# A fused attention and MLP kernel on eight cores: the six down products of an earlier block stand between the twelve up products of a block

## The chip, the cores and the metric

The kernel runs on one Trainium2 chip with all of its 8 cores. Every core runs the same program on its own share of the tokens (256 of 2048) and reads the same weights; the cores exchange nothing. The metric is the device time of the slowest core in microseconds (us), as the median of several runs. Engine names are those of the profile: PE is the matmul engine (TensorE), PEld its weight loads, DVE the vector engine, ACT the scalar engine, POOL is GpSimd, SP issues the transfers.

## The reference

Layer norm of x, then a small attention over heads within each token and a gated MLP side by side, and both are added to x:

```python
xn = _layernorm(x, axis=-1)                 # x: 2 x 1024 x 512, float32
x = x + attention(xn, Wq, bq, Wk, bk, Wv, bv) + ffn(xn, w1, w1_scale, w3, w3_scale, w2, w2_scale)

# ffn: the weights carry one scale per block of 128 x 128
g = xn @ (w1 * w1_scale).T                  # gate, 512 -> 1792
u = xn @ (w3 * w3_scale).T                  # up,   512 -> 1792
y = (silu(g) * u) @ (w2 * w2_scale).T       # down, 1792 -> 512
```

The MLP is nearly all of the work. All is float32.

## The kernel before

Each core holds 256 tokens. The 1792 inner columns of the MLP are cut into 14 blocks of 128 (`NBLK`, numbered 0 to 13; `LAST` is 13). To keep float32 accuracy, each operand is split into a high part and a rest ("hi" and "lo"), and every product is made three times: hi by hi, lo by hi, hi by lo.

For a block n the matmul engine makes
- the **gate**: 12 products of 256 columns into `ps_g` (three parts times four pieces of the 512 input columns), weights `gu_hi` and `gu_lo`, moving data `xT_hi` and `xT_lo`;
- the **up**: 12 products of the same kind into `ps_u`;
- the **down**: 6 products of 512 columns into `ps_y`, three for each half of the tokens (hi by hi, then `h_lo` by `dn_hi`, then `h_hi` by `dn_lo`). Here the hidden values `h_hi` and `h_lo` are what is loaded as weights, and the down matrix is what moves.

The other engines prepare and follow. Around one block n: when the gate is done (`g_done`), ACT computes `silu` into `gate` (L443). When the up is done (`u_done`), DVE multiplies the two in place in `ps_u` (`hidden_product`, L628), ACT copies this to `h_hi` (`hidden_hi`, L449) and DVE takes the rest `h_lo` (`hidden_lo`, L634). The weights are scaled on DVE (L616, L621) or ACT (L423), their hi part is made on ACT (gate and up L408, down L433), their lo part on POOL (gate and up L509, in the first blocks L529 and L534; down L514).

Each engine's order is written out by hand, and each runs strictly through its own list; semaphores say what must be done first. On PE the order is gate(1), up(1), and then for n from 2 to 13: gate(n), up(n), down(n-2). So a block's down comes two blocks late, and stands as one run of six behind the up (`DOWN_AT`, L50, and the loop at L354). Between blocks 3 and 4 stand the 24 products of keys, values and queries (L257). At the end, behind down(11), `last_downs` (L334) makes down(12) and down(13): first three products of each for the first half of the tokens, then twelve products of 256 columns in `ps_kv` and `ps_scale` for the second. It waits for `h_hi` of block 13 at its fourth product, and for `h_lo` of block 13 at its fifth.

Three waits matter below: a down waits for `hhi_done` and `dn_hi_done` ahead of its first product, for `hlo_done` ahead of its second and for `dn_lo_done` ahead of its third. An up waits for `hlo_done` of two blocks earlier, since `ps_u` has two halves. POOL's list in the first blocks is one row of seven subtractions and more, with `dn_lo` of block 0 behind the lo parts of block 2.

Of the kernel before, what the change touches and what calls it, by code (L numbers as in the profile page):

```python
# [13 lines left out]
P = 128  # L14
EPS = 1e-5
WARM_UP = 10
GATE, UP, DOWN = 0, 1, 2


def fused_block(nc: bass.Bass, x, constants, wq, wkv_all, gates, ups, gu_all, dn_all, out):  # L20
# [25 lines left out]
    DN_AT = {n: [n - 1] for n in range(4, NBLK - 2)} | {NBLK - 2: [NBLK - 3, NBLK - 2], LAST: [LAST]}  # L46
    DN_SCALE_AT = {EXP_STEP - 1: [EXP_STEP - 1], NBLK - 3: [LAST]}
    DN_SCALED_BY_DVE = [0, 1, EXP_STEP - 1, LAST]

    DOWN_AT = {n: [n - 2] for n in range(2, NBLK)}  # L50


    LN_STEPS = ["stats0", "moments0", "less_mean0", "stats1", "moments1", "variance", "inverse", "guess", "newton", "rstd"]

# [9 lines left out]
    def gu_count(n, m):  # L64

        return 2 * n + m + 1 if n < BY_MATRIX else BY_MATRIX + n + 1
# [8 lines left out]
    def hi_count(n, m):  # L75

        return gu_count(n, m) - len(FIRST)

    with ExitStack() as ctx:
# [133 lines left out]
        def _(pe):  # L213
# [75 lines left out]
                            last.then_inc(done, 1)  # L289
                low_weights(UP, ps_u, True).then_inc(u_done, 1)  # L290

            def gate_up(n):
                for m, ps_m, done, freed in ((GATE, ps_g, g_done, silu_done), (UP, ps_u, u_done, hlo_done)):
                    if n >= 2:
                        pe.wait_ge(freed, n - 1)
                    if (n, m) in FIRST:
                        pe.wait_ge(first_hi_done, FIRST.index((n, m)) + 1)
                    else:
                        pe.wait_ge(gu_hi_done, hi_count(n, m))
                    parts = [(kb, w, xt) for w, xt in ((gu_hi, xT_hi), (gu_hi, xT_lo), (gu_lo, xT_hi))  # L300
                             for kb in range(KB)]
                    for i, (kb, w, xt) in enumerate(parts):
                        if i == 2 * KB:
                            pe.wait_ge(gu_lo_done, gu_count(n, m))
                        last = pe.matmul(ps_m[:, n % 2, 0:T], w[:, n % GU_RING, m, kb * P:(kb + 1) * P], xt[:, kb, :],  # L305
                                         start=(i == 0), stop=(i == len(parts) - 1))
                    last.then_inc(done, 1)

            def down_parts(n):
                hi, lo = h_hi[:, n % H_RING], h_lo[:, n % H_RING]  # L310
                w_hi, w_lo = dn_hi[:, n % DN_RING], dn_lo[:, n % DN_RING]
                return [(hi, w_hi), (lo, w_hi), (hi, w_lo)]

            def down_tile(n, t, to, cols=slice(0, E), first=False, final=False):
                for i, (h, w) in enumerate(down_parts(n)):
                    if i == 1:
                        pe.wait_ge(hlo_done, n + 1)
                    if i == 2:
                        pe.wait_ge(dn_lo_done, n + 1)
                    last = pe.matmul(to, h[:, t * P:(t + 1) * P], w[:, cols], start=first and i == 0,  # L320
                                     stop=final and i == 2)
                return last

            def wait_down(n):
                pe.wait_ge(dn_hi_done, n + 1)
                pe.wait_ge(hhi_done, n + 1)

            def down(n):
                wait_down(n)
                for t in range(TILES):  # L330
                    last = down_tile(n, t, ps_y[:, t], first=n == 0, final=n == LAST - 2 and t == 1)
                last.then_inc(y_done, 1)

            def last_downs():  # L334

# [15 lines left out]
            for half in range(2):  # L351
                transpose_half(half)
            first_gate_up()
            for n in range(1, NBLK):  # L354
                gate_up(n)
                for earlier in DOWN_AT.get(n, []):
                    down(earlier)
                if n == 3:
                    keys_values_queries(0)

                    pe.wait_ge(silu_done, n + 1)
                    keys_values_queries(1)
                if n == 4:
                    pe.wait_ge(kv_moved, TILES)
# [458 lines left out]
```

## Time and profile before

| | |
|---|---|
| median of 3 runs | 85.43 us (85.37 to 85.44) |
| the profiled execution, its own time | 85.17 us |
| its span, first to last instruction, slowest core (core 3) | 83.4 us |
| spans of the 8 cores | 82.9 to 83.4 us |
| PE busy | 78.2 us, 94% of the span |
| weight loads (PEld) busy | 70.9 us, 85% |
| DVE, ACT, POOL busy | 79%, 65%, 67% |

The profiled execution took 85.17 us, 1.8 us more than its span (what lies ahead of the first and behind the last instruction), and 0.26 us less than the median of the runs. The table says that PE is hardly ever idle, but matmuls are pipelined, so a busy PE need not be one at its peak. What a product costs is read from the distance between the starts of two neighbours, and not from its duration.

### The profile page before, as it was taken

What the parts mean: (1) busy time and instruction counts of PE and PEld (TensorE: products, weight loads), DVE (VectorE), ACT (ScalarE), POOL (GpSimd) and SP (SyncE); (2) the same over time, 40 slices, a digit from 0 to 9 for tenths busy, and PEclk for the clock granted to TensorE, in tenths of its full rate; (3) what the DMA queues carried; (4) which work ended last, traced back from release to release, by engine and by line L of the source; (5) the groups of instructions that cost most, each with busy time, mean ns of one, the idle gap of its engine ahead of it and who ended that gap; (6) DMA issues with size and microseconds to landing.
All of it is one profiled execution on the core that took longest, in us unless ns stands there. A gap on an engine that the chain in (4) does not pass through costs nothing.

```text
span 83.4 us, 1378 instructions; the slowest of 8 cores (82.9 to 83.4 us)
## 1 busy us (share of the span) xinstructions
PE 78.2 (94%) x472; PEld 70.9 (85%) x472; DVE 65.6 (79%) x92; ACT 54.2 (65%) x118; POOL 56.2 (67%) x41
## 2 busy tenths in 40 slices
PE   2997899999999999999999999999999999999970
PEld 0354699998989999998989999898999989898860
DVE  2098999945996879988979799999999796715460
ACT  1646899886088609569393957999694876974000
POOL 4000679999979990894949689773979769498000
PEclk9999999988888888888888888888888888888888
DMA  1899899999899999999971000000000000000024
GB/s 30 249 200 282 299 337 299 329 322 375 297 345 358 362 318 260 340 375 330 297 247 65 1 0 0 0 8 0 0 0 0 0 0 0 0 0 8 0 109 143
DMA packets 5342, 13.72 MB, mean 165 GB/s; under 512 B 596, under 2 KB 852, under 8 KB 5208
## 3 DMA queue, kind: packets, MB, share of 16 engines
q1 hardware_dynamic: 5328, 13.63, 50.9%
q8 instruction: 4, 0.07, 0.3%
q14 instruction: 2, 0.02, 0.1%
q10 hardware_dynamic: 8, 0.01, 0.1%
HBM read 13.12 MB, written 0.52 MB: 164 GB/s over the span
## 4 chain that ended last, share of the span: by engine, by line
PE 87%; DVE 4%; DMA 4%; issue 1%; ACT 1%; DVEq 0%
PE ps_g L305 25%; PE ps_u L305 25%; PE ps_y L320 25%; DMA acc<-x 4%; PE ps_kv L257 3%; PE ps_g L257 3%; PE ps_g L271 1%; PE ps_scale L320 1%; PE ps_kv L320 1%; DVE stats L558 1%; PE ps_g L277 1%; PE ps_y L226 1%; DVE stats L564 1%; ACT xT_hi L394 1%; PE ps_u L286 1%
## 5 line engine op out<-in xcount | busy, mean ns | idle before, releaser
L514 POOL TENSOR_TENSOR dn_lo<-w_raw,dn_hi 128x512 fp32r<-128x512 f32 x14 | 19.4, 1392 | 10.5 <-ACT dn_hi L433 10.5
L509 POOL TENSOR_TENSOR gu_lo<-w_raw,gu_hi 128x1024 fp32r<-128x1024 f32 x10 | 23.9, 2392 | 1.6 <-ACT gu_hi L408 1.6
L443 ACT ACTIVATE gate<-ps_g 128x256 f32<-128x256 f32 x14 | 5.4, 383 | 12.5 <-PE ps_g L305 12.4
L423 ACT ACTIVATE w_raw<-w_raw,scale 128x128 f32<-128x128 f32 x40 | 12.9, 400 | 0.0
L616 DVE TENSOR_TENSOR w_raw<-w_raw,ps_scale 128x1024 f32<-128x1024 f32 x10 | 12.1, 1212 | 0.0
L320 PE MATMUL ps_y<-dn_hi,h_lo 128*128 128x512 f32 x26 | 11.3, 435 | 0.0
L320 PE MATMUL ps_y<-dn_hi,h_hi 128*128 128x512 f32 x26 | 11.3, 434 | 0.0
L320 PE MATMUL ps_y<-dn_lo,h_hi 128*128 128x512 f32 x26 | 11.2, 432 | 0.0
L408 ACT CAST gu_hi<-w_raw 128x1024 fp32r<-128x1024 f32 x10 | 10.5, 1048 | 0.2 <-DVE w_raw L616 0.2
L305 PEld LDWEIGHTS ps_g<-xT_hi,gu_hi 128*128 128x128 f32 x52 | 8.8, 214 | 0.9
L305 PE MATMUL ps_g<-xT_hi,gu_lo 128*128 128x256 f32 x52 | 9.2, 304 | 0.0
L628 DVE TENSOR_TENSOR ps_u<-gate,ps_u 128x256 f32<-128x256 f32 x14 | 6.0, 425 | 4.1 <-PE ps_u L305 4.1
L305 PE MATMUL ps_u<-xT_lo,gu_hi 128*128 128x256 f32 x52 | 9.1, 302 | 0.0
L305 PE MATMUL ps_u<-xT_hi,gu_hi 128*128 128x256 f32 x52 | 9.1, 302 | 0.0
L305 PE MATMUL ps_u<-xT_hi,gu_lo 128*128 128x256 f32 x52 | 9.1, 302 | 0.0
L305 PE MATMUL ps_g<-xT_lo,gu_hi 128*128 128x256 f32 x52 | 9.1, 302 | 0.0
L305 PE MATMUL ps_g<-xT_hi,gu_hi 128*128 128x256 f32 x52 | 9.0, 300 | 0.0
L433 ACT CAST dn_hi<-w_raw 128x512 fp32r<-128x512 f32 x14 | 8.7, 624 | 0.3
L634 DVE TENSOR_TENSOR h_lo<-ps_u,h_hi 128x256 fp32r<-128x256 f32 x14 | 5.8, 417 | 3.8 <-ACT h_hi L449 3.7
L305 PEld LDWEIGHTS ps_g<-xT_hi,gu_lo 128*128 128x128 f32 x52 | 8.0, 217 | 0.1
L305 PEld LDWEIGHTS ps_u<-xT_hi,gu_hi 128*128 128x128 f32 x52 | 8.0, 217 | 0.0
L305 PEld LDWEIGHTS ps_u<-xT_lo,gu_hi 128*128 128x128 f32 x52 | 8.0, 217 | 0.0
(121 smaller groups left out, 149.0 us busy)
## 6 DMA issues: line engine op xcount, KB each, us to landing
w_raw<-gu_all SPq DMA_DIRECT2D x12, 512.0 KB, 16.0
w_raw<-dn_all SPq DMA_DIRECT2D x14, 256.0 KB, 15.5
wq_raw<-wq SPq DMA_DIRECT2D x1, 1024.0 KB, 13.2
acc<-x SPq DMA_DIRECT2D x2, 256.0 KB, 3.3
w_raw<-gates SPq DMA_DIRECT2D x2, 256.0 KB, 6.3
w_raw<-ups SPq DMA_DIRECT2D x2, 256.0 KB, 6.9
wkv<-wkv_all SPq DMA_DIRECT2D x1, 512.0 KB, 10.4
out<-acc SPq DMA_DIRECT2D x1, 256.0 KB, 2.3
```

The lines of the kernel that those rows point to most:

```text
L257: last = pe.matmul(to, a[:, kb, cols], w[:, kb].rearrange("p m n -> p (m n)"), start=i == 0, stop=(i == len(parts) - 1))
L305: last = pe.matmul(ps_m[:, n % 2, 0:T], w[:, n % GU_RING, m, kb * P:(kb + 1) * P], xt[:, kb, :], start=(i == 0), stop=(i == len(parts) - 1))
L320: last = pe.matmul(to, h[:, t * P:(t + 1) * P], w[:, cols], start=first and i == 0, stop=final and i == 2)
L408: nc.scalar.copy(gu_hi[:, n % GU_RING], w_raw[:, n, GATE:UP + 1]).then_inc(gu_hi_done, 1)
L423: last = nc.scalar.mul(w, w, scale[:, n, s:s + 1])
L433: nc.scalar.copy(dn_hi[:, n % DN_RING], w_raw[:, n, DOWN]).then_inc(dn_hi_done, 1)
L443: nc.scalar.activation(gate[:, n % H_RING], ps_g[:, n % 2, 0:T], ACT.Silu).then_inc(silu_done, 1)
L509: nc.gpsimd.tensor_tensor(gu_lo[:, n % GU_RING], w_raw[:, n, GATE:UP + 1], gu_hi[:, n % GU_RING].bitcast(F32), ALU.subtract).then_inc(gu_l ...
L514: nc.gpsimd.tensor_tensor(dn_lo[:, n % DN_RING], w_raw[:, n, DOWN], dn_hi[:, n % DN_RING].bitcast(F32), ALU.subtract).then_inc(dn_lo_done, 1)
L616: nc.vector.tensor_tensor(w, w, scale_operand(scale_ps[:, n], 0, 2 * KB), ALU.mult).then_inc(gu_scaled, 1)
L628: nc.vector.tensor_tensor(up, gate[:, n % H_RING], up, ALU.mult).then_inc(prod_done, 1)
L634: nc.vector.tensor_tensor(h_lo[:, n % H_RING], ps_u[:, n % 2, 0:T], h_hi[:, n % H_RING].bitcast(F32), ALU.subtract).then_inc(hlo_done, 1)
```

## The change

The six products of down(n-2) no longer stand behind up(n) as one run. One of them stands behind every second product of up(n): up, up, down, up, up, down, and so on, six times. This holds for every n from 2 to 13; gate(n), the keys, values and queries, and `last_downs` stay as they are. The functions `down_parts`, `down_tile` and `wait_down` are only moved ahead of `gate_up` and are left out here.

```diff
-    DOWN_AT = {n: [n - 2] for n in range(2, NBLK)}
...
-            def gate_up(n):
+            def gate_up(n, woven=None):
...
                         last = pe.matmul(ps_m[:, n % 2, 0:T], w[:, n % GU_RING, m, kb * P:(kb + 1) * P], xt[:, kb, :],
                                          start=(i == 0), stop=(i == len(parts) - 1))
+                        if m == UP and woven is not None and i % 2 == 1:
+                            down_product(woven, i // 2)
                     last.then_inc(done, 1)
...
-            def down(n):
-                wait_down(n)
-                for t in range(TILES):
-                    last = down_tile(n, t, ps_y[:, t], first=n == 0, final=n == LAST - 2 and t == 1)
-                last.then_inc(y_done, 1)
+            def down_product(n, i):
+                t, part = divmod(i, 3)
+                if i == 0:
+                    wait_down(n)
+                if part == 1:
+                    pe.wait_ge(hlo_done, n + 1)
+                if part == 2:
+                    pe.wait_ge(dn_lo_done, n + 1)
+                h, w = down_parts(n)[part]
+                last = pe.matmul(ps_y[:, t], h[:, t * P:(t + 1) * P], w, start=n == 0 and part == 0,
+                                 stop=n == LAST - 2 and i == 5)
+                if i == 5:
+                    last.then_inc(y_done, 1)
...
-            for n in range(1, NBLK):
-                gate_up(n)
-                for earlier in DOWN_AT.get(n, []):
-                    down(earlier)
+            gate_up(1)
+            for n in range(2, NBLK):
+                gate_up(n, woven=n - 2)
```

PE's list at block 2, the first place, where up(2) and down(0) stand. Before:

```order
L305 MATMUL ps_u<-xT_hi,gu_hi 128x256 [waits gu_hi_done,hlo_done]
L305 MATMUL ps_u<-xT_hi,gu_hi 128x256 x3
L305 MATMUL ps_u<-xT_lo,gu_hi 128x256 x4
L305 MATMUL ps_u<-xT_hi,gu_lo 128x256 [waits gu_lo_done]
L305 MATMUL ps_u<-xT_hi,gu_lo 128x256 x3
L320 MATMUL ps_y<-dn_hi,h_hi 128x512 [waits hhi_done,dn_hi_done]
L320 MATMUL ps_y<-dn_hi,h_lo 128x512 [waits hlo_done]
L320 MATMUL ps_y<-dn_lo,h_hi 128x512 [waits dn_lo_done]
```

PE's list at the same place after the change:

```order
L322 MATMUL ps_u<-xT_hi,gu_hi 128x256 [waits gu_hi_done,hlo_done]
L322 MATMUL ps_u<-xT_hi,gu_hi 128x256
L338 MATMUL ps_y<-dn_hi,h_hi 128x512 [waits hhi_done,dn_hi_done]
L322 MATMUL ps_u<-xT_hi,gu_hi 128x256 x2
L338 MATMUL ps_y<-dn_hi,h_lo 128x512 [waits hlo_done]
L322 MATMUL ps_u<-xT_lo,gu_hi 128x256 x2
L338 MATMUL ps_y<-dn_lo,h_hi 128x512 [waits dn_lo_done]
L322 MATMUL ps_u<-xT_lo,gu_hi 128x256 x2
```

The product that waits for `dn_lo_done` had twelve up products and two down products ahead of it in this stage, and now has six and two.

PE's list at the end, from the last up products of block 13 over down(11) to the first products of `last_downs`, up to the one that waits for `h_lo` of block 13. Before:

```order
L305 MATMUL ps_u<-xT_hi,gu_lo 128x256 x3
L320 MATMUL ps_y<-dn_hi,h_hi 128x512 [waits hhi_done,dn_hi_done]
L320 MATMUL ps_y<-dn_hi,h_lo 128x512 [waits hlo_done]
L320 MATMUL ps_y<-dn_lo,h_hi 128x512 [waits dn_lo_done]
L320 MATMUL ps_y<-dn_hi,h_hi 128x512
L320 MATMUL ps_y<-dn_hi,h_lo 128x512 [waits hlo_done]
L320 MATMUL ps_y<-dn_lo,h_hi 128x512 [waits dn_lo_done]
L320 MATMUL ps_y<-dn_hi,h_hi 128x512 [waits att_ops,gu_scaled,hhi_done,dn_hi_done]
L320 MATMUL ps_y<-dn_hi,h_lo 128x512 [waits hlo_done]
L320 MATMUL ps_y<-dn_lo,h_hi 128x512 [waits dn_lo_done]
L320 MATMUL ps_y<-dn_hi,h_hi 128x512 [waits hhi_done,dn_hi_done]
L320 MATMUL ps_y<-dn_hi,h_lo 128x512 [waits hlo_done]
```

PE's list at the same place after the change:

```order
L322 MATMUL ps_u<-xT_hi,gu_lo 128x256 x2
L338 MATMUL ps_y<-dn_lo,h_hi 128x512 [waits dn_lo_done]
L300 MATMUL ps_y<-dn_hi,h_hi 128x512 [waits att_ops,gu_scaled,hhi_done,dn_hi_done]
L300 MATMUL ps_y<-dn_hi,h_lo 128x512 [waits hlo_done]
L300 MATMUL ps_y<-dn_lo,h_hi 128x512 [waits dn_lo_done]
L300 MATMUL ps_y<-dn_hi,h_hi 128x512 [waits hhi_done,dn_hi_done]
L300 MATMUL ps_y<-dn_hi,h_lo 128x512 [waits hlo_done]
```

Between the last up product of block 13 and the first product that needs `h_hi` of block 13 stood nine products of 512 columns, and now stand four. The lists of DVE, ACT, POOL and SP are the same in both kernels.

## Rows read from the trace of the kernel before

**Rows 1.** The page: busy time by engine; TensorE's granted clock in 40 slices.

```profile
PE 78.2 (94%) x472; PEld 70.9 (85%) x472; DVE 65.6 (79%) x92; ACT 54.2 (65%) x118; POOL 56.2 (67%) x41
...
PEclk9999999988888888888888888888888888888888
```

**Rows 2.** All waits of PE: line, releaser, total us, times, longest.

```profile
PE ps_g L216 <- DVE warm_up L728: 1.6, 1, 1.6
...
PE ps_g L271 <- ACT xT_hi L394: 0.3, 1, 0.3
```

**Rows 3.** The chain that ended last: start us, us, what it did.

```profile
7.52 0.14 issue
7.66 0.64 PE ps_y L226 x4
...
14.12 1.44 PE ps_u L305 x12
...
69.55 1.60 PE ps_u L305 x12
71.15 1.58 PE ps_y L320 x6
```

**Rows 4.** Timeline of PE, gate(12): start us, us, line, operation, count.

```profile
67.79 0.70 PE L305 MATMUL ps_g<-xT_hi,gu_hi 128*128 128x256 f32 x4
68.31 0.70 PE L305 MATMUL ps_g<-xT_lo,gu_hi 128*128 128x256 f32 x4
68.85 0.70 PE L305 MATMUL ps_g<-xT_hi,gu_lo 128*128 128x256 f32 x4
```

**Rows 5.** Timeline of all engines at down(0): start us, us, engine, line, operation, count.

```profile
17.04 1.29 POOL L514 TENSOR_TENSOR dn_lo<-w_raw,dn_hi 128x512 fp32r<-128x512 f32 x1
...
19.04 0.43 PE L320 MATMUL ps_y<-dn_lo,h_hi 128*128 128x512 f32 x1
```

**Rows 6.** Timeline of all engines at gate(1).

```profile
12.02 1.30 POOL L529 TENSOR_TENSOR gu_lo<-gate,gu_hi 128x512 fp32r<-128x512 f32 x1 [0.43 <-DVE gu_hi L593]
...
12.39 0.64 PE L305 MATMUL ps_g<-xT_hi,gu_hi 128*128 128x256 f32 x4
...
12.87 0.64 PE L305 MATMUL ps_g<-xT_lo,gu_hi 128*128 128x256 f32 x4
...
13.37 0.74 PE L305 MATMUL ps_g<-xT_hi,gu_lo 128*128 128x256 f32 x4
...
13.95 0.28 PE L305 MATMUL ps_u<-xT_hi,gu_hi 128*128 128x256 f32 x1
```

**Rows 7.** Timeline of all engines behind up(13), to the first product of down(13).

```profile
75.75 0.43 PE L320 MATMUL ps_y<-dn_hi,h_hi 128*128 128x512 f32 x1
...
76.02 0.43 PE L320 MATMUL ps_y<-dn_hi,h_lo 128*128 128x512 f32 x1
...
76.03 0.43 DVE L628 TENSOR_TENSOR ps_u<-gate,ps_u 128x256 f32<-128x256 f32 x1 [0.57 <-PE ps_u L305]
...
76.50 0.37 ACT L449 CAST h_hi<-ps_u 128x256 fp32r<-128x256 f32 x1 [0.96 <-DVE ps_u L628]
...
76.90 0.42 DVE L634 TENSOR_TENSOR h_lo<-ps_u,h_hi 128x256 fp32r<-128x256 f32 x1 [0.44 <-ACT h_hi L449]
...
77.33 0.43 PE L320 MATMUL ps_y<-dn_hi,h_hi 128*128 128x512 f32 x1
...
78.12 0.43 PE L320 MATMUL ps_y<-dn_hi,h_hi 128*128 128x512 f32 x1
```

**Rows 8.** Timeline of all engines around keys, values and queries.

```profile
22.80 0.62 ACT L390 CAST wqkv_hi<-wq_sum 128x512 fp32r<-128x512 f32 x1 [2.75 <-DVE wq_sum L639]
...
24.87 0.96 PE L257 MATMUL ps_kv<-wqkv_hi,xT_hi 128*128 128x384 f32 x4
```

**Rows 9.** Timeline of all engines at the end of the attention.

```profile
72.05 1.22 DVE L712 TENSOR_TENSOR acc<-acc,att_out 128x1024 f32<-128x1024 f32 x1
...
72.14 4.76 POOL L514 TENSOR_TENSOR dn_lo<-w_raw,dn_hi 128x512 fp32r<-128x512 f32 x3 [1.14 <-ACT dn_hi L433]
```

More of the change, by code:

```diff
@@ L290, in first_gate_up @@
                 low_weights(UP, ps_u, True).then_inc(u_done, 1)
-            def gate_up(n):
[L293 to L307, printed above, removed]
             def down_parts(n):
@@ L326, in wait_down @@
                 pe.wait_ge(hhi_done, n + 1)
-            def down(n):
-                wait_down(n)
-                for t in range(TILES):
-                    last = down_tile(n, t, ps_y[:, t], first=n == 0, final=n == LAST - 2 and t == 1)
-                last.then_inc(y_done, 1)
+            def gate_up(n, woven=None):
+                for m, ps_m, done, freed in ((GATE, ps_g, g_done, silu_done), (UP, ps_u, u_done, hlo_done)):
+                    if n >= 2:
+                        pe.wait_ge(freed, n - 1)
+                    if (n, m) in FIRST:
+                        pe.wait_ge(first_hi_done, FIRST.index((n, m)) + 1)
+                    else:
+                        pe.wait_ge(gu_hi_done, hi_count(n, m))
+                    parts = [(kb, w, xt) for w, xt in ((gu_hi, xT_hi), (gu_hi, xT_lo), (gu_lo, xT_hi))
+                             for kb in range(KB)]
+                    for i, (kb, w, xt) in enumerate(parts):
+                        if i == 2 * KB:
+                            pe.wait_ge(gu_lo_done, gu_count(n, m))
+                        last = pe.matmul(ps_m[:, n % 2, 0:T], w[:, n % GU_RING, m, kb * P:(kb + 1) * P], xt[:, kb, :],
+                                         start=(i == 0), stop=(i == len(parts) - 1))
+                        if m == UP and woven is not None and i % 2 == 1:
+                            down_product(woven, i // 2)
+                    last.then_inc(done, 1)
+            def down_product(n, i):
[11 more added lines that the diff above has]
+                    last.then_inc(y_done, 1)
             def last_downs():
```

## The prediction

> **What bounds the kernel now.** I read the busy times first: PE is busy for 78.2 of 83.4 us [rows 1], so something else can bound the kernel only if PE waits. The list of PE's waits comes next. It has three entries, all before 10 us [rows 2]; behind that PE is never held up for long enough to be listed. The chain that ended last agrees: from block 1 on it is nothing but PE, with 1.60 us for an up (and as much for a gate) and 1.58 for a down in each block [rows 3]. So the end is set by two things alone: how fast PE's own list streams, and whether an operand comes too late for it. The granted clock is at full speed in the first slices and at about 0.8 of it from there to the end (digits 9 and 8) [rows 1]; an up group took 1.44 us before the fall and 1.60 after it [rows 3].
>
> Two numbers measure the stream. Twelve products of 256 columns and six of 512 move the same 3072 columns, yet the first take 1.60 us and the second 1.58 [rows 3]. That is 0.133 us for a product of 256 and 0.263 for one of 512, whose half is 0.1315. So a short product costs about 2 ns more than its columns. Something other than streaming, probably the load of the next weights, just fails to hide behind a short product and does hide behind a long one.
>
> **The change part by part.** No product is added or removed. Three things change: which product stands beside which, when the down products ask for their operands, and when the up is finished.
>
> *The stream.* Behind each long product stand two short ones. If a long one lets weight loading run ahead, the short ones behind it might cost only their columns. The most that the twelve up products can then save is 1.60 - 1.58 = 0.02 us a block; with 12 woven blocks (2 to 13) that is 0.24 us. The trace shows one switch from long to short in each block, where the gate follows the down: the first four gate products take 68.31 - 67.79 = 0.52 us, the next four 0.54 [rows 4], where four cost 0.53 on average. So there is a gain at the switch, of 0.01 us or less. The way back shows a small loss: the second down product starts 0.27 behind the first, 76.02 behind 75.75 [rows 7], where 0.263 is the mean. Were that loss 3 ns at each of the 5 added switches of 12 blocks, with no gain at all, it would be +0.18 us. The range of this term is -0.24 to +0.18. I take -0.10: gains and losses at a switch partly cancel, but the gain stands in the rows more clearly.
>
> Here the Trainium skill says something else, in "TensorE: Matmul & The Clock Gate", sections "LDWEIGHTS (loading the stationary operand)" and "Back-to-back issue gap": loading 128 columns takes some 107 ns, and a warm product costs its columns plus a fixed 2.5 ns. By that the load is hidden behind 133 ns anyway, the 2 ns are paid by each product wherever it stands, and this term would be 0 in place of -0.10. The 0.02 us between twelve short and six long products fits that rule too; the quick first gate products do not.
>
> *Down products ask earlier.* The third product of a down, which needs `dn_lo`, had twelve up products and two down products ahead of it in its stage; now six and two. It comes 6 x 0.133 = 0.80 us earlier; the first comes 10 x 0.133 = 1.33 earlier, the second 1.07. In the later blocks these operands lie ready for longer than that. In block 2 one does not: POOL ends `dn_lo` of block 0 at 17.04 + 1.29 = 18.33, and PE uses it at 19.04 [rows 5], with 0.71 us to spare. Now PE wants it at 19.04 - 0.80 = 18.24, when it is not yet there. POOL works through a full list at that point, so it comes no sooner.
> What PE loses on top of the lateness is read at block 1, where the same happened: POOL ended a `gu_lo` at 12.02 + 1.30 = 13.32, and the four products that needed it took from 13.37 to 13.95, 0.58 us where the four ahead from 12.39 to 12.87 took 0.48 [rows 6]. Counted back by 0.48 from 13.95, the first ran as if it had started at 13.47, so 0.15 behind POOL's end. So the third product of down(0) runs as from 18.33 + 0.15 = 18.48, and **PE loses 0.24 us** there (0.10 if the release cost only 0.01, 0.30 if 0.21). Nothing behind it takes that back: PE is the chain to the end.
>
> *The up is finished later.* In a woven block five down products stand ahead of the last up product, so `u_done` comes 5 x 0.263 = 1.31 us later, while the block ends when it did. Waiting for it is DVE's `hidden_product` (L628), and behind it on DVE's list the scaling of later weights and the attention; ACT's `h_hi` and DVE's `h_lo` follow. A delay handed on through lists doesn't grow, so all of this comes at most 1.31 us later relative to PE. The closest operand that I find behind it is one of the keys, values and queries: the query part of `wqkv_hi`, made from a sum that DVE has behind its product of block 2, ends at 22.80 + 0.62 = 23.42 and is used at 24.87 [rows 8], with 1.45 us to spare. It holds, by a little. This costs nothing, except at the end.
>
> At the end no block comes behind that could cover it. Call E the time at which the up products of block 13 have run. Before, E was 75.75; the product on DVE started at E + 0.28, `h_hi` ended at 76.87, E + 1.12, and `h_lo` at 77.32, E + 1.57. PE first needed `h_hi` of block 13 at 78.12, E + 2.37 [rows 7], and `h_lo` 0.26 later. So both had over a microsecond to spare.
> Now four long products stand behind E in place of nine. PE wants `h_hi` at E + 4 x 0.263 = E + 1.05, and `h_lo` at E + 1.32. `h_hi` is there at E + 1.12 at the soonest, `h_lo` at E + 1.57. From a writer's end to PE's start the chain shows 0.14 us [rows 3], and block 1 gave 0.15 with the effect on the next product; since the hidden values are what PE loads as weights, I take 0.20. Then the second product of down(13) runs at E + 1.77 where E + 1.32 was due: **0.45 us lost** (0.39 with 0.14, 0.51 with 0.26). The rest of `last_downs` needs nothing later than that, and DVE's last additions wait for PE.
>
> *The sum.* 0.24 + 0.45 - 0.10 = +0.59 us. On the profiled execution of 85.17 us that is 85.76. The median of the runs is 0.26 higher, so the median goes from 85.43 to 86.02.
>
> **The rivals.**
>
> *The stream gains nothing or loses.* The 2 ns belong to each product wherever it stands, or a switch costs as much as it gives. For it: 1.60 and 1.58 fit a fixed price. Against it: the 0.52. The time is 85.43 + 0.69 = 86.12, up to 86.30 with the loss above.
>
> *The stream gains all that it can.* Every short product of a woven up falls to half a long one: -0.24, so 85.43 + 0.69 - 0.24 = 85.88. For it: two short ones behind a long one is just what the first gate products show. Against it: the way back costs something. Even this doesn't pay for the two waits.
>
> *DVE gets late at the end.* The 1024-column addition of the attention (L712) ran at 72.05, behind DVE's product of block 12, and now comes 1.31 later, at 73.36 or after. POOL's three `dn_lo` (4.76 us from 72.14, where 3 x 1.29 would be 3.87) run slower beside it [rows 9], and the two may hold each other up. `h_lo` of block 12 stands behind that addition on DVE, and PE wants it 0.26 behind the start of down(12), which stood at 77.33 [rows 7] and stays there, so at 77.59. With 0.42 for itself and 0.20 of release, the addition may end at 76.97 at the latest; if it ended 0.5 us behind that, PE would lose 0.5 there and the product of block 13 would be late too. The time would be 86.5 to 86.8. Against it: from 73.36 with 1.22 us it ends at 74.6, more than 2 us before that point.
>
> *Not slower.* For this PE must win back 0.69 us elsewhere, and the stream has only 0.24. The granted clock has more: at full speed an up group took 1.44 in place of 1.60 [rows 3], a tenth less. If the woven list kept the clock at full speed for longer, or got it back, each microsecond would give 0.1, and from some 6 or 7 us on the kernel would be even or ahead, at 85.4 or less. For it: the mix of weight loads and columns changes from block 2 on, right where the clock falls. Against it: the digit is 8 in every slice behind that, under gates, ups, downs and queries alike [rows 1].
>
> **How the numbers follow.** I give the forecast 0.50 (86.02), no gain or a loss in the stream 0.22 (86.12 to 86.30), the full gain 0.08 (85.88), DVE late 0.12 (86.5 to 86.8), not slower 0.08 (85.4 or less, or near 85.5). The two waits may each be off by 0.1 or so. The range from 85.65 to 86.55 holds all but the last and most of the case ahead of it. 0.2%, about what a measurement of this kernel can tell from no change, is 0.17 us: slower means above 85.60. Only the last case is not there; I split it into 0.04 faster and 0.04 within 0.2%, and give 0.92 to slower.
>
> **What would show it.** Right: PE's list of waits or the gaps in its timeline show some 0.2 us ahead of the third down product of block 2, and 0.3 and 0.2 at the fourth and fifth product of `last_downs`, and no other behind 10 us. A woven block takes 4.76 to 4.78 us from gate to gate. DVE's L628 starts 1.3 us later against the gate than before, and sits idle longer ahead of it. Wrong: if the woven stretch of eighteen products takes under 3.15 or over 3.20 us (3.18 before), the stream was misjudged; if PE waits in other blocks, the slack was; if the fifth product of `last_downs` follows the fourth without a gap, the end was.

## The result and the profile after

| | before | after |
|---|---|---|
| median of the runs | 85.44 us (85.37 to 85.44) | 86.52 us (86.22 to 86.87) |
| the profiled execution, its own time | 85.17 us | 86.22 us |
| spans of the 8 cores | 82.9 to 83.4 us | 83.8 to 84.4 us |

The changed kernel is slower by 1.08 us: ratio 1.0118, 95% interval 1.0076 to 1.016. The forecast was 86.02 with a range to 86.55. The direction held and the time lies in the range, near its upper end; the loss is 1.8 times the 0.59 us forecast.

The page of the kernel after: busy time by engine, the granted clock, the chain by engine, and the group of DVE's product, whose last columns are busy us, mean ns, and idle time ahead of it (it answers to [rows 1]).

```profile
PE 79.3 (94%) x472; PEld 71.1 (84%) x472; DVE 63.7 (75%) x92; ACT 54.1 (64%) x118; POOL 56.1 (66%) x41
...
PEclk9999999988888888888888888888888888888888
...
PE 75%; DVE 8%; POOL 7%; DMA 5%; issue 1%; SPq 0%; DVEq 0%; POOLq 0%
...
L636 DVE TENSOR_TENSOR ps_u<-gate,ps_u 128x256 f32<-128x256 f32 x14 | 6.0, 427 | 11.0 <-PE ps_u L322 11.0
```

PE is as busy as before, and the clock falls in the same slice. What is new is POOL in the chain, with 7%, and DVE's product (L636 now), which waits 11.0 us for the up; before it was 4.1.

Waits of PE after, all of them: line, releaser, total us, times, longest (they answer to [rows 2]).

```profile
PE ps_g L213 <- DVE warm_up L736: 1.6, 1, 1.6
PE ps_y L223 <- DVE xn L591: 0.4, 1, 0.4
PE ps_g L268 <- ACT xT_hi L402: 0.3, 1, 0.3
```

The list is as short as before and shows none of the new waits. A reader who stops here would say that PE lost nothing. The same list for the weight loads (PEld) has three entries that the kernel before doesn't have: 0.3 us for `dn_lo` in block 2, and 0.5 and 0.2 in `last_downs`. The starts in the timeline show what they cost, at two places.

The first is block 2. Timeline of the kernel after, POOL, PE and two of the weight loads: start us, us, engine, line, operation, count (it answers to [rows 5]).

```profile
17.34 1.28 POOL L522 TENSOR_TENSOR dn_lo<-w_raw,dn_hi 128x512 fp32r<-128x512 f32 x1
...
18.18 0.44 PE L322 MATMUL ps_u<-xT_lo,gu_hi 128*128 128x256 f32 x2
...
18.67 0.21 PEld L338 LDWEIGHTS ps_y<-dn_lo,h_hi 128*128 128x128 f32 x1 [0.27 <-POOL dn_lo L522]
18.68 0.55 PE L338 MATMUL ps_y<-dn_lo,h_hi 128*128 128x512 f32 x1
18.79 0.49 PEld L322 LDWEIGHTS ps_u<-xT_lo,gu_hi 128*128 128x128 f32 x2
...
19.06 0.43 PE L322 MATMUL ps_u<-xT_lo,gu_hi 128*128 128x256 f32 x2
```

Two short products at 18.18 take 0.27, so the third down product was due at 18.45. POOL ended its operand at 17.34 + 1.28 = 18.62, and it started at 18.68: 0.23 late. The product behind it followed after 0.38, where a long product takes 0.26: another 0.12. The weight loads show where that comes from. Where PE doesn't wait, a product's load starts together with the product ahead of it, within 4 ns; the late product's load starts with the product itself (18.67), and the next load 0.12 behind that (18.79), as much later as its product at 19.06. Together this core lost 0.35 us; the eight lost 0.23 to 0.42, 0.33 in the mean.

The second place is the end. Timeline of the kernel after, from the last product of down(11) over `last_downs` (L300); it answers to [rows 7].

```profile
77.76 0.44 PE L338 MATMUL ps_y<-dn_lo,h_hi 128*128 128x512 f32 x1
...
78.02 0.43 PE L300 MATMUL ps_y<-dn_hi,h_hi 128*128 128x512 f32 x1
...
78.03 0.43 DVE L636 TENSOR_TENSOR ps_u<-gate,ps_u 128x256 f32<-128x256 f32 x1 [1.89 <-PE ps_u L322]
78.28 0.43 PE L300 MATMUL ps_y<-dn_hi,h_lo 128*128 128x512 f32 x1
...
78.50 0.37 ACT L457 CAST h_hi<-ps_u 128x256 fp32r<-128x256 f32 x1 [2.29 <-DVE ps_u L636]
78.55 0.43 PE L300 MATMUL ps_y<-dn_lo,h_hi 128*128 128x512 f32 x1
78.90 0.42 DVE L642 TENSOR_TENSOR h_lo<-ps_u,h_hi 128x256 fp32r<-128x256 f32 x1 [0.44 <-ACT h_hi L457]
...
79.02 0.52 PE L300 MATMUL ps_y<-dn_hi,h_hi 128*128 128x512 f32 x1
...
79.38 0.55 PE L300 MATMUL ps_y<-dn_hi,h_lo 128*128 128x512 f32 x1
...
79.77 0.43 PE L300 MATMUL ps_y<-dn_lo,h_hi 128*128 128x512 f32 x1
```

Four long products run at 77.76, 78.02, 78.28 and 78.55, each 0.26 or 0.27 behind the one before. Then the distances are 0.47, 0.36 and 0.39: the fourth, fifth and sixth product of `last_downs` come 0.21, 0.10 and 0.12 late, 0.43 us in all. From the first up product of block 13 to the last product of the kernel it is 6.23 us before and 6.65 after, within 0.02 us on all cores.

In between, each block got a little longer. The chain of the kernel before, gates 5 and 13 (start us, us, what), two rows not shown so far:

```profile
34.54 1.60 PE ps_g L305 x12
...
72.73 1.60 PE ps_g L305 x12
```

The chain of the kernel after, with POOL's part, and the gates of blocks 5 and 13:

```profile
12.31 1.30 POOL gu_lo L537
13.61 3.77 POOL gu_lo L542 x3
17.38 1.25 POOL dn_lo L522
18.68 0.55 PE ps_y L338
...
35.11 1.60 PE ps_g L322 x12
...
73.41 1.60 PE ps_g L322 x12
```

Eight blocks take 72.73 - 34.54 = 38.19 us before and 73.41 - 35.11 = 38.30 after: 4.774 and 4.787 a block. The starts in the trace give 4.7733 and 4.7867, the same on all eight cores, so a woven block costs **13 ns more**; for twelve that is 0.16 us.

So the profile accounts for 0.33 + 0.43 + 0.16 = 0.92 us. Measured inside the executions, from the first product of gate(1) that waits for POOL to the last product, the eight cores took 66.97 us before and 67.85 after, in the mean, 0.88 more. What follows the last product is as long as before, 2.93 us. The rest lies ahead of that stretch, in when a core gets going: 0.15 us in the mean of the cores in these two executions. It differs between executions: in those of the first four experiments this stretch begins between 13.16 and 13.44 us, in the mean of the cores, where the kernel before has 13.19.

### The profile page after: what moved, and what is told of

Read it like the earlier page. It is cut to its first block, busy times and chain, and to the rows that moved or that the text cites. A ratio compares the mean times of both kernels' runs of the same rounds, so it can differ in the third digit from the quotient of the medians.

```text
span 84.4 us, 1378 instructions; the slowest of 8 cores (83.8 to 84.4 us)
## 1 busy us (share of the span) xinstructions
PE 79.3 (94%) x472; PEld 71.1 (84%) x472; DVE 63.7 (75%) x92; ACT 54.1 (64%) x118; POOL 56.1 (66%) x41
## 4 chain that ended last, share of the span: by engine, by line
PE 75%; DVE 8%; POOL 7%; DMA 5%; issue 1%; SPq 0%; DVEq 0%; POOLq 0%
PE ps_y L338 22%; PE ps_u L322 22%; PE ps_g L322 21%; DMA acc<-x 5%; POOL gu_lo L542 4%; PE ps_g L254 3%; PE ps_kv L254 3%; PE ps_y L300 2%; POOL gu_lo L537 2%; POOL dn_lo L522 1%; DVE w_raw L618 1%; DVE gu_hi L601 1%; DVE xT_lo L607 1%; PE ps_scale L300 1%; PE ps_kv L300 1%
## 5 line engine op out<-in xcount | busy, mean ns | idle before, releaser
L636 DVE TENSOR_TENSOR ps_u<-gate,ps_u 128x256 f32<-128x256 f32 x14 | 6.0, 427 | 11.0 <-PE ps_u L322 11.0
L322 PEld LDWEIGHTS ps_u<-xT_lo,gu_hi 128*128 128x128 f32 x52 | 11.2, 219 | 1.0
L322 PEld LDWEIGHTS ps_u<-xT_hi,gu_lo 128*128 128x128 f32 x52 | 11.1, 218 | 1.0
L322 PE MATMUL ps_u<-xT_lo,gu_hi 128*128 128x256 f32 x52 | 11.1, 303 | 0.0
L322 PE MATMUL ps_u<-xT_hi,gu_hi 128*128 128x256 f32 x52 | 11.1, 302 | 0.0
L322 PE MATMUL ps_u<-xT_hi,gu_lo 128*128 128x256 f32 x52 | 11.1, 300 | 0.0
L338 PE MATMUL ps_y<-dn_lo,h_hi 128*128 128x512 f32 x24 | 10.6, 442 | 0.1
L322 PEld LDWEIGHTS ps_u<-xT_hi,gu_hi 128*128 128x128 f32 x52 | 10.0, 217 | 0.5
L338 PE MATMUL ps_y<-dn_hi,h_hi 128*128 128x512 f32 x24 | 10.5, 437 | 0.0
L338 PE MATMUL ps_y<-dn_hi,h_lo 128*128 128x512 f32 x24 | 10.5, 436 | 0.0
```

The costliest lines, as they stand in the source:

```text
L338: last = pe.matmul(ps_y[:, t], h[:, t * P:(t + 1) * P], w, start=n == 0 and part == 0, stop=n == LAST - 2 and i == 5)
L636: nc.vector.tensor_tensor(up, gate[:, n % H_RING], up, ALU.mult).then_inc(prod_done, 1)
```

## The experiments

Kernels that keep a part of the old order get the function `down` of the kernel before back. The first four ran on one chip beside 31 runs of the kernel before, which took 85.07 to 87.14 us, median 85.46. So the first runs of before, within 0.07 us, were closer together than that kernel's runs are, and ratios have intervals of 0.4%. The spans of the cores tell more: their mean for before was 83.185 us (cores whose clock stayed at 1.00 are left out). Differences to it are given with a 95% interval from the scatter of the executions.

**Block 2 not woven.**

```diff
-                gate_up(n, woven=n - 2)
+                gate_up(n, woven=n - 2 if n != 2 else None)
+                if not (n != 2):
+                    down(n - 2)
```

> All blocks woven but block 2, whose down(0) is a run behind its up again. Theory: the changed kernel loses 0.35 us at the third product of down(0), since dn_lo of block 0 comes too late from POOL. Without it the time is 0.35 us below the changed kernel, some 0.6 to 0.75 us above the kernel before, and PE's timeline shows no gap between 14 us and the end. Rival: what the changed kernel lost early comes from the weaving itself or from a late start of the run, and the time stays within 0.1 us of the changed kernel.

Measured: 85.94 us, ratio 1.0035 (0.9995 to 1.0074); core spans +0.56 us (0.48 to 0.63). The gap at `dn_lo` is gone (0.26 and 0.27 between the first products of down(0)), and the three at the end stay (0.20, 0.10, 0.12). What is left, end and stream, should be 0.43 + 11 x 0.013 = 0.58; it is.

**Block 13 not woven.**

```diff
+                gate_up(n, woven=n - 2 if n != LAST else None)
+                if not (n != LAST):
+                    down(n - 2)
```

> All blocks woven but block 13, whose down(11) is a run behind its up again. Theory: the changed kernel loses 0.43 us in the last products, because h_hi and h_lo of block 13 are made behind an up that ends 1.31 us later. Without it the time is 0.43 us below the changed kernel, some 0.5 to 0.65 above the kernel before, and the last 18 products follow each other without a gap. Rival: DVE is late at the end for another reason (the attention's last addition), and a gap stays there.

Measured: 85.80 us, ratio 1.0031 (0.9989 to 1.0073); core spans +0.51 us (0.42 to 0.60). The end has no gap: its products follow at 0.26, and from up(13) to the last product it is 6.23 us again. Block 2 keeps its wait (0.28 + 0.12 on core 0, 0.37 in the mean of the cores). Wait and stream make 0.37 + 0.15 = 0.52. Both this kernel and the one ahead of it lie nearer to the kernel before than was expected, since the expectations started from the 1.08 of the first runs, which the gaps don't make up in full.

**Only blocks 3 to 12 woven.**

```diff
+                gate_up(n, woven=n - 2 if 2 < n < LAST else None)
+                if not (2 < n < LAST):
+                    down(n - 2)
```

> Blocks 3 to 12 woven, blocks 2 and 13 as before. Theory: both waits are gone, and what is left is the stream, 13.4 ns a block in the trace of the changed kernel, so 10 x 13.4 ns = 0.13 us above the kernel before, with 4787 ns from gate to gate in a woven block. Rival 1: the two waits were all of it, and the time equals that of the kernel before within 0.05 us. Rival 2: the changed kernel has a third loss that the trace of one run does not show (its runs spread over 0.65 us, those of the kernel before over 0.07), and the time stays 0.3 us or more above, with the same spread.

Measured: 85.45 us, ratio 0.9982 (0.9935 to 1.003); core spans +0.02 us (-0.07 to 0.12). No gap anywhere behind block 1, and every woven block takes 4.787 us, so 0.13 us of loss stands in the trace while the spans show hardly any of it: by its time the first rival is right, by its trace the theory. A term of 0.13 is at the edge of what this comparison can tell. In the profiled execution the stretch from gate(1) to the last product is 0.07 us longer than before; its block 2, with the order of before, is 0.06 shorter, since the clock fell some 0.5 us later in it. The three kernels together say where the loss is: taking away one wait takes away about half of it, taking away both leaves next to nothing. Weaving itself gains nothing in any block.

**`dn_lo` of block 0 earlier on POOL.** The changed kernel, with that subtraction ahead of the lo part of up(2) on POOL's list:

```diff
+                    if n == 2 and m == GATE:
+                        down_lo(0)
-                if n >= 2:
+                if n > 2:
                     down_lo(n - 2)
```

> The changed kernel, all 12 blocks woven, with one change on POOL: dn_lo of block 0 is made ahead of the lo part of the up weights of block 2 instead of behind it, so 1.25 us earlier. Theory: the wait in block 2 comes from POOL's order alone; dn_lo is there a microsecond before its use, the up's lo part (wanted at the ninth up product, behind four down products) still comes in time, and the time is 0.35 us below the changed kernel, like that of the kernel with block 2 not woven (within 0.1). Rival: the wait only moves to the lo part of the up weights, and the time stays within 0.1 us of the changed kernel.

Measured: 85.84 us, ratio 1.0014 (0.9968 to 1.0061); core spans +0.51 us (0.43 to 0.59). Timeline of this kernel, core 0, POOL and PE:

```profile
15.49 1.29 POOL L522 TENSOR_TENSOR dn_lo<-w_raw,dn_hi 128x512 fp32r<-128x512 f32 x1
...
17.72 0.44 PE L338 MATMUL ps_y<-dn_lo,h_hi 128*128 128x512 f32 x1
```

The operand is ready at 16.78, a microsecond early, and the wait is gone, though block 2 is still woven. No other wait came in its place: the up's lo part, which POOL now makes later, was still in time on all cores. So the cause there was POOL's place for that step, and not the weaving as such.

**Only block 13 woven, and the changed kernel again.** These and the next two ran on a second chip. There the granted clock stayed at 1.00 in all slices, and the kernel before took 78.53 us.

```diff
+                gate_up(n, woven=n - 2 if n == LAST else None)
+                if not (n == LAST):
+                    down(n - 2)
```

> The kernel before with block 13 alone woven. Theory: the last products wait 0.20 us for h_hi and 0.22 for h_lo of block 13 (0.43 in all, as in the changed kernel), the 10 blocks ahead keep 4773 ns from gate to gate, and the time is 0.4 us above the kernel before. Rival: the wait at the end needs a DVE that is late from eleven woven blocks ahead (each product 1.3 us later), and with one woven block it is under 0.2 us.

> The changed kernel once more, with more runs. What is found in its trace adds up to 0.35 + 0.42 + 0.16 = 0.93 us, and its four runs stood 1.08 above the kernel before. Theory: the rest is chance in the early transfers of single cores, and the time is 0.8 to 1.0 us above the kernel before. Rival: the early wait on POOL lets late transfers through to the end, which the kernel before hides, and the time stays 1.1 us or more above.

Measured: 79.65 us for block 13 alone, ratio 1.0134 (1.0064 to 1.0205), core spans +0.64 us; 79.93 for the changed kernel, ratio 1.018 (1.0113 to 1.0246), core spans +1.25 us (1.12 to 1.37). The changed kernel there, PE's waits of core 1 (columns as above) and the timeline of core 0 at the end:

```profile
PE ps_y L338 <- POOL dn_lo L522: 0.2, 1, 0.2
PE ps_y L300 <- ACT h_hi L457: 0.2, 1, 0.2
```

```profile
72.18 0.47 PE L300 MATMUL ps_y<-dn_hi,h_hi 128*128 128x512 f32 x1 [0.17 <-ACT h_hi L457]
72.55 0.50 PE L300 MATMUL ps_y<-dn_hi,h_lo 128*128 128x512 f32 x1
72.89 0.40 PE L300 MATMUL ps_y<-dn_lo,h_hi 128*128 128x512 f32 x1
```

Both waits are the same two, and each is dearer: 0.60 at the end where 0.43 was (from the first product of up(13) to the last of all, 6.10 us in both kernels, against 5.50 in a later one on this chip that leaves block 13 unwoven), and 0.37 + 0.11 in block 2 on core 0. With block 13 alone woven the wait at the end is the same, so it needs no woven block ahead of it. DVE, ACT and POOL take as long as before (`h_hi` 0.37 us and `h_lo` 0.42 at the end in both), while the products that cover them are over sooner. A third wait is new: keys and values wait some 0.1 us for `wqkv_hi`. The prediction had 1.45 us of slack there and let 1.31 of it go; with the faster PE that is no longer enough. The stream costs nothing here: 4.260 us a block, woven or not. 0.60 + 0.48 + 0.1 = 1.2 us is what the spans show. So the time is that of the rival (1.1 us or more), but its mechanism, late transfers that reach the end, is not: the end loses as much as with block 13 alone woven.

**Three down products behind every six up products**, blocks 3 to 12, once on the second chip and again on a third one, whose clock stayed at 1.00 as well:

```diff
-                        if m == UP and woven is not None and i % 2 == 1:
-                            down_product(woven, i // 2)
+                        if m == UP and woven is not None and i % 6 == 5:
+                            for j in range(3):
+                                down_product(woven, i // 6 * 3 + j)
...
+                gate_up(n, woven=n - 2 if 2 < n < LAST else None)
```

> Blocks 3 to 12 woven in coarser pieces: six up products, three down products, six, three. Theory A (each change of width costs the same): one switch pair more than before in place of five, so 13.4 / 5 = 2.7 ns more than before, 4776 ns from gate to gate. Theory B (a long product loses 3 ns when it stands alone; a run of three makes it good, and a run of short ones gains 4 ns behind a long one): 4773 minus 2 = 4771 ns. Either way there is no wait in block 2 or at the end, and the time equals that of the kernel before within 0.2 us.

> Blocks 3 to 12 in pieces of six up products and three down products, with more runs and, if the chip grants it, at the lower clock. At full clock its blocks took 4253.5 ns where those of the kernel before took 4260. Theory B (a long product that stands alone loses 3 ns, in a run only the first does): no loss at 0.81 either, 4768 to 4773 ns from gate to gate where the kernel before has 4773 and the changed kernel 4787. Theory A (each change of width costs the same): 4776. The time equals that of the kernel before within 0.2 us.

Measured: 78.02 us in a single run, beside 78.53 for before; 78.83 in ten runs on the third chip, beside 78.90, ratio 1.0001 (0.9953 to 1.0049), core spans -0.12 us (-0.24 to 0.00). A block takes 4.2535 us in place of 4.260, and blocks 4 to 12 lose no more than 0.03 us to any wait. On the third chip keys and values wait for `wqkv_hi` on three of the eight cores, 0.2 to 0.5 us. So one arrangement does gain in the stream, 6.5 ns a block or 0.07 us in ten, at full clock; the times can't tell it from nothing, and at 0.81 it wasn't run.

**One down product behind every fourth product of gate and up**, blocks 5 to 12; then the same without block 10, on the third chip:

```diff
-                        if m == UP and woven is not None and i % 2 == 1:
-                            down_product(woven, i // 2)
+                        if woven is not None and i % 4 == 3:
+                            down_product(woven, m * 3 + i // 4)
...
+                gate_up(n, woven=n - 2 if 4 < n < LAST and n != 10 else None)
```

> Blocks 5 to 12 woven wider: one down product behind every fourth product of the gate and the up together, so again six switch pairs a block, with four short products between two long ones instead of two. Theory A (each change of width costs the same): 13.4 ns more than before, 4787 ns from gate to gate, as in the changed kernel. Theory B (a run of three or more short products gains 4 ns behind a long one, a run of two only 2): 6 times 4.2 gained, 6 times 3.1 lost against a stream without any of it, so about the period before, 4770 to 4774 ns.

> One down product behind every fourth product of gate and up in blocks 5 to 12, but block 10, where the earlier down had to wait 1 us for its operands. Each of the six long products stands alone, with four short ones between. At 0.81: theory A 4787 ns from gate to gate, as in the changed kernel; theory B (a lone long product loses 3 ns whatever stands between, and the first two short ones behind it gain 2 each where a third follows) 6 times 3.1 less 4.0, so 4770 to 4774. At full clock the first look showed 4266.5 where the kernel before has 4260. No wait is left in the woven blocks.

Measured: 80.52 us (before 78.53) and 79.68 us (before 78.90), a single run each; core spans +1.5 and +0.8 us. A woven block without a wait takes 4.2665 us, 6.5 ns more than unwoven. That is neither theory: both were put in numbers for 0.81, which none of these chips granted, and at 1.00 six single down products cost nothing in the changed kernel and 6.5 ns here, so switches don't all cost the same. The rest are waits, 0.2 us of them at the third product of `last_downs`, which needs a `dn_lo`. The chain of the first of the two, around block 10's first down product:

```profile
52.72 1.28 ACT L459
54.04 0.25 issue
54.30 1.28 ACT w_raw L439 x4
55.60 0.63 ACT dn_hi L449
56.27 0.50 PE ps_y L338
```

ACT had a table load (L459) and four scalings ahead of `dn_hi`, and PE waited 1.0 us for that. With block 10 left as a run, the wait moved one block on. Timeline of the second kernel, core 0, ACT, POOL and PE:

```profile
58.63 0.62 ACT L449 CAST dn_hi<-w_raw 128x512 fp32r<-128x512 f32 x1
...
59.30 0.50 PE L338 MATMUL ps_y<-dn_hi,h_hi 128*128 128x512 f32 x1
...
59.65 1.30 POOL L530 TENSOR_TENSOR dn_lo<-w_raw,dn_hi 128x512 fp32r<-128x512 f32 x1
...
61.00 0.50 PE L338 MATMUL ps_y<-dn_lo,h_hi 128*128 128x512 f32 x1
```

Both down products start 0.05 us behind the end of their operand. The earlier the down asks, the more blocks have an operand that is late. The prediction held that in the later blocks these operands lie ready for longer than the move takes; that is true for the six products of the change, and false for a move twice as far.

**Both waits covered.** The changed kernel with POOL's new order, and with all nine products of down(12) ahead of down(13) in `last_downs`; third chip:

```diff
-                    if t == 0:
-                        wait_down(LAST)
+                wait_down(LAST)
+                for t, cols, to in OUT_PIECES:
```

> The changed kernel, all 12 blocks woven, with dn_lo of block 0 made earlier on POOL and, at the end, all nine products of down(12) ahead of down(13), so that 1.6 us instead of 0.8 stand between down(11) and the first product that needs h_hi of block 13. Theory: both waits come from missing cover alone, so PE has no gap behind 14 us; the switches of the stream stay. What is won at the end is partly given back, since the three last additions of DVE (0.69, 0.42, 0.42) now come in one row behind the last products: some 0.3 us. The time is 0.3 to 0.6 us above the kernel before at a granted clock of 0.81. Rival: the wait for h_hi and h_lo stays although there is more cover, because DVE or ACT is late for another reason; then the time is 0.8 or more above.

Measured: 79.87 us, ratio 1.0138 (1.0012 to 1.0264); core spans +0.85 us (0.64 to 1.07). PE's gaps at the end are gone: up(13) to the last product is 5.52 us, where the changed kernel had 6.10 at this clock. But what follows the last product grew from some 2.9 us to 3.6. DVE at the end, core 0, first of the changed kernel on the second chip, then of this one:

```profile
73.33 0.69 DVE L787 TENSOR_TENSOR acc<-acc,ps_y 128x512 f32<-128x512 f32 x1 [0.24 <-PE ps_y L300]
74.04 0.42 DVE L787 TENSOR_TENSOR acc<-acc,ps_kv 128x256 f32<-128x256 f32 x1
74.75 0.42 DVE L787 TENSOR_TENSOR acc<-acc,ps_scale 128x256 f32<-128x256 f32 x1 [0.29 <-PE ps_scale L300]
```

```profile
72.96 0.69 DVE L789 TENSOR_TENSOR acc<-acc,ps_y 128x512 f32<-128x512 f32 x1 [0.37 <-PE ps_y L300]
73.56 0.41 DVE L789 TENSOR_TENSOR acc<-acc,ps_kv 128x256 f32<-128x256 f32 x1
73.89 0.41 DVE L789 TENSOR_TENSOR acc<-acc,ps_scale 128x256 f32<-128x256 f32 x1
```

In the changed kernel the first two additions run while PE still works, and only the last is left behind. Here `ps_y` is complete six short products later, and DVE does all three in a row behind it. The 0.6 us won on PE are given back on DVE. And keys and values wait again, 0.15 us on core 0 and 1.0 on core 1, there mostly for `wqkv_lo` (DVE). On cores 2 and 7 block 2 waits after all, some 0.2 us, for the `gu_lo` that POOL now makes later, and block 3 as long for its `dn_lo`: at this clock the wait that POOL's new order took away comes back there at another operand. So the time lies where the rival had it, with no wait for `h_hi` or `h_lo`. The two waits can be moved, but not for nothing.

**Gate and up products alternate**, blocks 6 to 11 of the kernel before; third chip. This measures the stream by itself: the neighbour of each short product changes, its length doesn't.

```diff
+                    for m, ps_m in ((GATE, ps_g), (UP, ps_u)):
+                        last[m] = pe.matmul(ps_m[:, n % 2, 0:T], w[:, n % GU_RING, m, kb * P:(kb + 1) * P], ...)
...
-                gate_up(n)
+                if 5 < n < LAST - 1:
+                    gate_up_alternate(n)
+                else:
+                    gate_up(n)
```

> The kernel before, with gate and up products alternating in blocks 6 to 11: all of 256 columns, but each goes to another bank than its neighbour (ps_g, ps_u), and the down is one run as before. Theory: what a switch costs comes from the change between 256 and 512 columns, so the period stays what it is (4773 ns at 0.81, 4260 at full clock). Rival: it comes from the change of bank or of accumulator, and 23 changes where there was one add 50 ns or more.

Measured: 80.03 us in a single run (before 78.90); core spans +1.4 us. The products themselves cost what they did, 120 ns each, alternating or in a run, and an alternating block without a wait takes 4.265 us in place of 4.260, where the rival asked for 50 ns more. So which sum a short product goes to matters little for its price; the length of its neighbour matters more. The time went to waits. PE of core 0 at the worst place, around down(8):

```profile
57.66 0.50 PE L336 MATMUL ps_y<-dn_lo,h_hi 128*128 128x512 f32 x1 [0.18 <-POOL dn_lo L533]
...
59.47 0.35 PE L320 MATMUL ps_g<-xT_hi,gu_hi 128*128 128x256 f32 x1 [0.61 <-issue]
```

The first product waits for `dn_lo`. The row of the second names no releaser; DVE's `h_lo` ended at 59.36, 0.11 us ahead of it, and in this order the free half of `ps_u` is asked for at the first product of a block, twelve products earlier than before. That this is the cause was not tried.

## Why the prediction was right, and where it was off

**What bounds the kernel.** Right: PE's stream and late operands. Apart from when a core gets going, no kernel lost time in another way, except the one whose last additions came behind PE.

**The stream, -0.10: the sign was wrong.** It measured +0.16. The step that failed is "the gain stands in the rows more clearly": it took four quick gate products behind a down [rows 4] for what two short ones behind each long one would do. The starts of the traces, averaged over seven blocks of all eight cores, show what holds (ns from a product's start to the next, at clock 0.81):

| | before | after |
|---|---|---|
| a short product behind a short one | 133.2 | 133.6 |
| a short product behind a long one | 131.7 | 131.5 |
| a long product behind a short one | 265.0 | 265.5 |
| a long product behind a long one | 262.6 | none |

So a product saves 2 or 3 ns when the one ahead of it is long. A run of six downs gives this to five long products and to the first of the gate; woven, it goes to six short ones, and all six long ones pay in full. That is about half of the 13 ns: the eighteen products of up and down take 3185.1 ns in place of 3177.9. The gate loses the other 6, 1601.5 in place of 1595.4; its first four products take 0.53 us (before, 0.52 [rows 4]). Timeline of PE, gate(12) after:

```profile
68.45 0.70 PE L322 MATMUL ps_g<-xT_hi,gu_hi 128*128 128x256 f32 x4
68.98 0.70 PE L322 MATMUL ps_g<-xT_lo,gu_hi 128*128 128x256 f32 x4
```

The product ahead of the gate is a down in both kernels. But behind a run of six its second product takes 130.2 ns, behind a single one 134.0. So the quick gate products in which the prediction read a gain were those behind a run, and a single long product doesn't give them. The prediction named this loss as the far end of the range of its term, 3 ns at each added switch or +0.18, and as the rival that the stream gains nothing or loses, 86.12 to 86.30. That rival had the stream right. Why the products ahead matter wasn't tried.

The Trainium skill ("TensorE: Matmul & The Clock Gate", section "Back-to-back issue gap") has a fixed 2.5 ns on top of each product's columns, which would have made this term 0. That would have been nearer, but the rows don't agree that every product pays it: 131.5 and 133.6 stand for the same 256 columns.

**`dn_lo` in block 2, +0.24: right in mechanism, 0.33 measured.** POOL ended that operand 0.17 us behind the moment when PE was due on core 0, where the prediction had 0.09 from core 3 of the kernel before; the cores differ (0.23 to 0.42 lost). The price of the release, taken as 0.15, came as 0.06 ahead of the late product and 0.12 ahead of the next. The experiment with POOL's order shows that this wait is the whole of the loss there.

**The end, +0.45: 0.43 measured.** The steps came as worked out: DVE's product at E + 0.28 with E now 77.75, `h_hi` done at E + 1.12, `h_lo` at E + 1.57, the second product of down(13) at 79.38, E + 1.63, and a remainder behind it. Only the places differ a little: 0.21 and 0.10 at the fourth and fifth product, where 0.3 and 0.2 were named, and 0.12 at the sixth. A product whose operand comes late delays the next one too, here as in block 2.

**Earlier down products in the later blocks, later `u_done`: nothing, as forecast.** No woven block from 3 to 12 shows a gap. Counted from the start of gate(13), one block behind that of gate(12) (68.45 and 4.787 after, 67.79 and 4.773 before [rows 4]), DVE's product starts at 4.79 us (3.47 before [rows 7]), 1.32 later, where 1.31 was forecast.

**The rivals.** DVE late at the end did not happen: the `h_lo` product of down(12) follows the first at 0.26 (78.28 behind 78.02). The clock did not pay for anything either; it is 0.81 from end to end of the long stretch. Windows of the kernel after: stretch, its us, PE busy, granted clock, DMA share, GB/s.

```profile
24.00:44.00 20.00, 20.00 (x122) 0.81 1.01 322
44.00:64.00 20.00, 20.00 (x127) 0.81 0.02 6
64.00:78.00 14.00, 14.00 (x89) 0.81 0.00 0
```

**The size.** Of the 0.49 us by which the loss exceeds the forecast, 0.26 is the stream, 0.09 the wait in block 2, -0.02 the end. The remaining 0.16 lies outside the stretch from gate(1) to the last product; runs of one kernel scatter by more than that from execution to execution. What sets it wasn't settled: the changed kernel's second set of runs, meant for it, came at another clock. With this much unexplained, that the time lies in the range, 0.03 us under its top, is partly luck.

**What would have shown it wrong.** The prediction would have looked for the gaps in PE's list of waits or in its timeline; PE's list never showed them at this clock. One of its signs of being right did not come: a block takes 4.787 us from gate to gate, where 4.76 to 4.78 was named. And its limit for a misjudged stream, under 3.15 or over 3.20 us for the eighteen products, was too wide: they took 3.185 in place of 3.178, inside the limit, with the sign of the term reversed, and the gate's half of the loss lies outside those eighteen.

## What to carry to other kernels

Weaving one stage into another moves two deadlines at once: the woven stage asks for its operands earlier, and the stage around it is finished later; in a loop the middle may hide both, so price the first and the last pass, where nothing covers them. Price a mixed stream from the starts of many neighbours of each kind, and not from one switch; and count a late operand with the next product's weight load, some 0.1 us on top of the lateness. When a wait at the end is covered by reordering, look at which sum is completed later, and who is waiting for it.

## What the hardware showed that was not expected

The granted clock is no property of the kernel. Where the two kernels and the first four experiments ran, it fell to 0.81 on nearly all cores; in 6 of the 31 executions of the kernel before a pair of neighbouring cores kept 1.00, and their spans were 76.1 to 78.4 us beside some 83 of the others. On two other chips, with the same program on all eight cores, it stayed at 1.00 to the end in nearly every execution, and the kernel before took 78.5 to 78.9 us in place of 85.4. The Trainium skill ("TensorE: Matmul & The Clock Gate", section "Seeing it yourself") has a limit of 13/16 as soon as three cores of a die run dense matmuls, stated for the default power profile; the 0.81 agrees with it, the two chips with 1.00 do not, and which profile they had isn't on record.

With the faster clock the same change cost more, 1.25 us of span in place of about 1.0, though every product is quicker: the waits are set by engines that don't speed up (`h_hi` and `h_lo` of block 13 take 0.37 and 0.42 us at either clock).

The price of mixing lengths depends on the clock as well. At 0.81 six single down products cost 13 ns a block over one run of six; at 1.00 they cost nothing in sum (the eighteen products lose 9 ns, and the gate's twelve win them back), two runs of three gain 6.5, and single ones behind every four short ones lose 6.5. So there is no one price for a switch.
